# X W waits for the inner hop of the previous graph one block at a time

**Profiler page.** How to read it: one execution, slowest core, us unless ns; L and a number is a source line. 1 busy time by engine, 2 the same in 40 slices (tenths; PEclk the granted TensorE clock), 3 DMA queues, 4 the chain that set the end, 5 groups by cost and what they waited for, 6 DMA issues and landing times.

```text
span 401.5 us, 8201 instructions
## 1 busy us (share of the span) xinstructions
PE 386.6 (96%) x2389; PEld 343.3 (86%) x2389; DVE 329.3 (82%) x891; ACT 294.1 (73%) x669; POOL 310.4 (77%) x493
## 2 busy tenths in 40 slices
PE   8999998999999999999999999999999999999991
PEld 5888997888889989988899899888989998898881
DVE  4587886879888888888889888888898888878865
ACT  3667666658788777787877778888777787877563
POOL 1146687688888888888888888888888888878745
PEclk9999999999999999999999999999999999999998
DMA  7744355536685766777677766866666678441002
GB/s 197 154 87 101 69 130 135 135 74 153 153 155 131 148 147 154 148 159 153 155 148 129 154 157 144 154 156 160 147 138 141 153 122 137 98 115 54 26 29 78
DMA packets 160962, 51.96 MB, mean 129 GB/s; under 512 B 134035, under 2 KB 160148, under 8 KB 160918
## 3 DMA queue, kind: packets, MB, share of 16 engines
q1 hardware_dynamic: 150096, 44.33, 52.4%
q10 hardware_dynamic: 10822, 7.11, 6.7%
HBM read 36.18 MB, written 15.23 MB: 128 GB/s over the span
## 4 chain that ended last, share of the span: by engine, by line
PE 81%; ACT 5%; issue 4%; POOL 4%; DVE 3%; POOLq 2%; ACTq 0%; DVEq 0%
PE vh_ps L1196 30%; PE go_ps L1196 28%; PE u_ps L1196 11%; PE e_ps L1196 10%; ACT x L579 1%; ACT z L506 1%; PE vh_ps L1238 1%; POOLq L339 1%; PE go_ps L1210 1%; DVE et L907 1%; POOL at_lo L331 1%; POOL xw L389 1%; POOL et_lo L331 1%; ACT u_ps L511 1%; PE ta_ps L1205 1%
## 5 line engine op out<-in xcount | busy, mean ns | idle before, releaser
L331 POOL TENSOR_TENSOR v_lo<-v,v_hi 128x512 fp32r<-128x512 f32 x30 | 38.9, 1298 | 13.0 <-ACT v_hi L478 12.7
L331 POOL TENSOR_TENSOR at_lo<-at,at_hi 128x512 fp32r<-128x512 f32 x32 | 41.5, 1298 | 8.0 <-ACT at_hi L478 8.0
L915 DVE SCALAR_TENSOR_TENSOR e_ps<-e_ps,row_inv,xw 128x256 f32<-128x256 f32 x64 | 28.3, 488 | 23.2 <-PE e_ps L1196 22.9
L1196 PE MATMUL vh_ps<-w_lo,xt_hi 128*128 128x512 f32 x128 | 43.5, 421 | 0.2 <-DVE v L988 0.2
L389 POOL TENSOR_TENSOR xw<-xw,bias 128x512 f32<-128x512 f32 x32 | 41.5, 1297 | 2.4 <-ACT xw L516 2.4
L331 POOL TENSOR_TENSOR xt_lo<-xt,xt_hi 128x512 fp32r<-128x512 f32 x30 | 38.8, 1296 | 5.0 <-ACT xt_hi L478 5.0
L579 ACT ACTIVATE x<-y,ln_shift,ln_rstd 128x256 f32<-128x256 f32 x64 | 35.0, 595 | 7.7 <-POOL ln_shift L340 7.7
L331 POOL TENSOR_TENSOR et_lo<-et,et_hi 128x512 fp32r<-128x512 f32 x29 | 37.8, 1302 | 3.3 <-ACT et_hi L478 3.3
L478 ACT ACTIVATE v_hi<-v 128x512 fp32r<-128x512 f32 x32 | 20.2, 631 | 27.4 <-DVE v L988 27.2
L1196 PE MATMUL vh_ps<-w_hi,xt_lo 128*128 128x512 f32 x128 | 39.9, 393 | 0.0
L1196 PE MATMUL vh_ps<-w_hi,xt_hi 128*128 128x512 f32 x128 | 39.8, 392 | 0.0
(11 more groups left out here) (170 smaller groups left out, 1252.1 us busy)
## 6 DMA issues: line engine op xcount, KB each, us to landing
x<-in_x SPq DMA_DIRECT2D x32, 256.0 KB, 2.9
adjs<-in_adj SPq DMA_DIRECT2D x128, 64.0 KB, 3.6
result<-res SPq DMA_DIRECT2D x31, 256.0 KB, 3.0
xs<-in_x SPq DMA_DIRECT2D x120, 64.0 KB, 3.2
x_rows<-x ACTq DMA_DIRECT2D x26, 256.0 KB, 4.8
x1s<-x_rows SPq DMA_DIRECT2D x104, 64.0 KB, 2.8
si_all<-si_rows SPq DMA_DIRECT2D x24, 128.0 KB, 4.2
wk<-in_L_gnn_Wk SPq DMA_DIRECT2D x3, 256.0 KB, 4.0
```

The source lines that it names most:

```text
L331: nc.gpsimd.tensor_tensor(dst, src, hi.bitcast(f32), ALU.subtract).then_inc(finished, 1)
L915: nc.vector.scalar_tensor_tensor(e_ps[:, b], e_ps[:, b], row_inv[:, b:b + 1], xw[:, c % 2, b, D:2 * D], ALU.mult, ALU.add).then_inc(v_h, 1)
L1196: last = nc.tensor.matmul(dst, lh[:, kb, rows], rh[:, kb], start=first, stop=True, skip_group_check=True)
```

**Timings so far.**

| what | value |
|---|---|
| time, median of 3 | 403.52 us (402.81 to 406.05) |
| profiled execution | 403.3 us, its span 401.5 us |
| PE busy | 386.6 us (96%) |
| PEld (weight loads of PE) busy | 343.3 us (86%) |
| DVE busy | 329.3 us (82%) |
| POOL (GpSimd) busy | 310.4 us (77%) |
| ACT (ScalarE) busy | 294.1 us (73%) |
| share of PE in the chain that ended last | 81% |
| L988, DVE, `v<-vh_ps,row_inv,xw`, 64 instructions | 28.0 us, mean 479 ns |
| L1196, PE, `vh_ps<-w_lo,xt_hi`, 128 instructions | 43.5 us, mean 421 ns |
| L1196, PE, `vh_ps<-w_hi,xt_lo` and `w_hi,xt_hi`, 128 each | 39.9 and 39.8 us, mean 393 and 392 ns |

**Task.**

```python
# layer 0, for one graph
Xw = X @ Wv + bv
e  = leaky_relu(sj[None, :] + si[:, None] + ab, 0.2)    # sj, si = Xw @ aw
E  = A * exp(e)
T  = E / (sum(E, -1) + 1e-12)
H  = X @ W0 + T @ X @ W1 + T @ T @ X @ W2 + biases
x1 = layernorm(X + relu(H))
# layer 1
agg = (A @ x1) / max(rowsum(A), 1e-6)
out = layernorm(x1 + relu(concat(x1, agg) @ W.T))
```

**Change tried.**

`inner_hop` signals `v_v` after each of its two instructions rather than once after the second, so `v_v` counts two for each graph. `vh_product` waits for the previous graph's block b right ahead of the six matmuls that write bank b, rather than once for both blocks ahead of all twelve. The two other users of `v_v`, `high_v` on ScalarE and `go_last` at the end, wait for the second block, which is the same point as before.

```diff
             def high_v(c):
                 if here(c):
-                    act.wait_ge(v_v, done(c))
+                    act.wait_ge(v_v, done_block(c, NB - 1))
                     high(v_hi[:], v[:], a_v)
...
                     for b in range(NB):
-                        last = nc.vector.scalar_tensor_tensor(v[:, b], vh_ps[:, b, 0:D], row_inv[:, b:b + 1],
-                                                              xw[:, c % 2, b, 0:D], ALU.mult, ALU.add)
-                    last.then_inc(v_v, 1)
+                        nc.vector.scalar_tensor_tensor(v[:, b], vh_ps[:, b, 0:D], row_inv[:, b:b + 1],
+                                                       xw[:, c % 2, b, 0:D], ALU.mult, ALU.add).then_inc(v_v, 1)
...
             def vh_product(c, blocks=range(NB)):
                 if here(c):
-                    if here(c - 1):
-                        pe.wait_ge(v_v, done(c - 1))
                     for b in blocks:
+                        if here(c - 1):
+                            pe.wait_ge(v_v, done_block(c - 1, b))
                         last = product(vh_ps[:, b], (xt_hi[:, c % 3], xt_lo[:, c % 3]), (w10_hi, w10_lo), b)
...
-                pe.wait_ge(v_v, done(LAST))
+                pe.wait_ge(v_v, done_block(LAST, NB - 1))
                 pe.wait_ge(v_x1t, done(LAST))
```

**Estimate beforehand.** The prediction took TensorE to pace 24 rounds of 11.51 us from about 90 to 358 us, each losing 0.20 us to the wait for block 1. 403.5 - 24 x 0.20 (4.8) = 398.7 us, range 397.3 to 401.5 us.

**After the run.** The edit saved 1.2% of the run time.

| | before | after |
|---|---|---|
| time, median of 4 | 403.16 us (402.31 to 406.05) | 398.45 us (398.42 to 398.79) |
| ratio to before | | 0.9879, 95% interval 0.9849 to 0.991 |
| span of the profiled execution | 401.5 us | 396.6 us |
| PE busy | 386.6 us | 381.5 us |
| DVE, POOL busy | 329.3, 310.4 us | 329.3, 310.4 us |

The kernel is 1.2% faster. VectorE and GpSimd do the same work for the same time; what shrank is TensorE's busy time, by 5.1 us, and ScalarE's by 1.5 us (294.1 to 292.6 us).

A forecast was written before the change was run, and what follows sets the result against it.

The forecast's parts named there:

- The main cause: First weight load of X W in TensorE-paced rounds: waits for block 1 of `v`, losing 0.20 us a round.
- The loss that the page does not book as idle: TensorE weight loads: pairs follow 0.24 us apart; X W's first load, due at 205.23, began at 205.43.
- The slack of block 0: First X W load after the change: block 0 done at 204.98, a quarter of a microsecond before the load is due.
- The second bank: X W's wait for block 1: six matmuls later, some 1.4 us, when `v` has long ended.
- The rival that a wait between the banks breaks the overlap of loads and matmuls: X W: each round pays 0.20 us at both banks, 408.3 us; chance of slower by over 1%: 0.04.
- The other engines follow: Steady rounds: engines busy 73 to 82% keep up at 11.31 us; VectorE's path keeps about 0.2 us of slack.
- The term that was mis-sized: Gain in the steady rounds: 24 x 0.20 = 4.8 us, rounds of 11.31 us instead of 11.51 us.

**Why the prediction was right.**

The prediction was 398.7 us in a range of 397.3 to 401.5 us, with 70% on a gain of over 1%; 398.45 us was measured, a gain of 1.2%.

**The main cause.** In 23 steady rounds, each of which TensorE paces, its first weight load of X W stood behind VectorE's second instruction of `v`, though the matmuls behind that load write the bank that the first instruction had already read. With the wait on block 0 alone the load starts on pace, and a round takes 11.34 us rather than 11.51 us. From the first steady X W to the outer hop behind the last one the two profiled executions differ by 267.62 - 263.37 = 4.25 us. With the signals kept but the wait for both blocks put back, the kernel took 403.06 us, against 402.9 us for the kernel before beside it: all of the gain hangs on what TensorE waits for.

**The loss that the page does not book as idle.** The prediction found the loss in the gap between weight loads, 0.44 us where 0.24 us is the pace, while the page lists no more than 0.2 us of idle time for the X W matmuls, from one wait in the ramp (the rounds up to about 90 us). That reading held. The matmuls of the first pass of X W fell from 43.5 to 40.3 us busy in sum, and those of the other passes stayed. The Trainium skill, "Perfetto Trace Analysis", section "Identifying the Most-Contended Engine", says that matmul busy share is a poor measure of how close TensorE is to its limit, since its instructions are pipelined; the trace agrees, with PE busy 96% both before and after.

**The slack of block 0.** The prediction put block 0 of `v` about 0.25 us ahead of the load that waits for it. In the kernel after it ends at 202.15 + 0.48 = 202.63 and the load starts at 202.87, 0.24 us later. With one more VectorE instruction ahead of block 0, which delayed `v` by 0.34 us, the load came 0.14 us late and rounds took 11.46 us. So 0.34 - 0.14 = 0.20 us of the 0.24 us is usable; the signal takes the rest (a load held by it starts 0.05 us after `v`). That kernel took 402.43 us.

**The second bank.** The prediction said that the wait for block 1 is long satisfied and costs nothing. In the kernel after, the first load for the second bank comes 1.28 us behind the first load of X W (202.87 to 204.15), over a microsecond after `v` is complete. With that same instruction between the blocks, so that block 1 came 0.33 us later, the round stayed at 11.34 us; the kernel took 399.97 us, 1.5 us more than without the instruction, but its profiled execution was only 0.04 us longer in the rounds, and what else it lost (1.1 us in all) lay at the start and the end. The rival that a wait between the banks breaks the overlap of loads and matmuls (408.3 us) fell already with the changed kernel: its X W takes 2.76 us in the chain, with the wait in the middle of it. That the two banks may be told apart at all fits the Trainium skill, "PSUM — Partial Sum Buffer", section "PSUM bank collisions raise a hardware error", by which two engines may be in different banks at a time, but not in the same partitions of one bank. The trace agrees: with the instruction between the blocks, the X W matmuls for bank 0 run from 203.75 us while VectorE works on bank 1 from 203.63 to 204.11 us.

**The other engines follow.** The prediction expected none of them to take over the pace at about 11.31 us. None did: VectorE and GpSimd were busy for 329.3 and 310.4 us both before and after, ScalarE for 294.1 and 292.6 us, and VectorE's idle time ahead of the outer hop's evictions fell from 23.2 to 18.9 us in sum.

**The term that was mis-sized.** The gain was put at 24 x 0.20 = 4.8 us, rounds of 11.31 us. The rounds gave 4.25 us. Both factors were a little too high. Only 23 of the 24 X W were held: before the first of them stand two more weight loads, and in the kernel before it began loading 0.22 us behind the load ahead of it, as in the kernel after (0.21 us); `v` had ended at 90.10 us, 0.09 us earlier. It took 2.78 us of the chain, the 23 X W behind it 2.93 to 2.97 us each. The timeline of the kernel before there, and further down the first load of the outer hop in a steady round:

```profile
89.22 0.88 DVE L988 SCALAR_TENSOR_TENSOR v<-vh_ps,row_inv,xw 128x256 f32<-128x256 f32 x2
...
89.97 0.24 PEld L1234 LDWEIGHTS u_ps<-ident,scores 128*128 128x128 f32 x2
...
90.19 0.30 PEld L1196 LDWEIGHTS vh_ps<-w_lo,xt_hi 128*128 128x128 f32 x2
...
208.07 0.42 PEld L1196 LDWEIGHTS e_ps<-v_lo,et_hi 128*128 128x128 f32 x2
```

and after:

```profile
205.53 0.42 PEld L1195 LDWEIGHTS e_ps<-v_lo,et_hi 128*128 128x128 f32 x2
```

And a late load is not a loss in full: from the first load of X W to the first load of the outer hop behind it passed 2.64 us before (205.43 to 208.07) and 2.66 us after (202.87 to 205.53), so the loads made up 0.02 us of the 0.20 us on the way. 4.25 us over 23 X W is 0.185 us each.

That the time still fell within 0.3 us of the forecast is in part luck. The spans of the profiled executions differ by 401.5 - 396.6 = 4.9 us, of which 0.67 us came ahead of the steady rounds, and nothing behind them (43.43 and 43.45 us). Against 402.9 us, the median of 19 later executions of the kernel before, the gain is 4.45 us.

**The 0.67 us at the start.** By what the traces show it is not the change's. With the wait for both blocks kept everywhere but in the steady rounds, the first steady X W still started at 89.71 us, as early as with the change in full (89.78; before 90.45). The two traces part at 11.07 us, ahead of the first wait that was changed: from there the four transposes of x took 1.05 us before and 0.66 us after. By the second pass of the first X W, still ahead of that wait, they are 0.73 us apart. What set the moment at which TensorE became quick was not tested.

**What to carry to other kernels.**

Where two engines pass a pair of PSUM banks between them, signal and wait for each bank; it pays by about as much as the last signal is late for the first use, here 0.2 us a round of the 0.4 us between the two instructions. On TensorE look for such a loss in the spacing of weight loads, not in its idle time, and take a little off what the loads show, since they catch up. Multiply only by the rounds in which TensorE sets the pace and its load is in fact held, here 23: in the ramp the same edit gave nothing that the first steady round still shows.

**What the runs showed of the hardware.**

At the start of the kernel TensorE is slow, and not for the same time in every profiled execution. At 9.36 to 10.64 us the pairs of 258-column matmuls follow each other 0.43 us apart, against 0.24 us in the steady rounds, although the granted clock is 1.00 in these windows of the profile. In the kernel after, the transposes of x and X W were quick from then on; in the kernel before TensorE became so about a microsecond later:

```profile
11.07 1.05 PE L1205 MATMUL ta_ps<-ident,x 128*128 128x128 f32 x4
11.78 1.17 PE L1196 MATMUL vh_ps<-w_lo,xt_hi 128*128 128x512 f32 x2
12.78 0.63 PE L1196 MATMUL vh_ps<-w_hi,xt_lo 128*128 128x512 f32 x2
```

and after:

```profile
11.07 0.66 PE L1204 MATMUL ta_ps<-ident,x 128*128 128x128 f32 x4
11.49 0.71 PE L1195 MATMUL vh_ps<-w_lo,xt_hi 128*128 128x512 f32 x2
12.05 0.63 PE L1195 MATMUL vh_ps<-w_hi,xt_lo 128*128 128x512 f32 x2
```

By 12.78 and 12.05 us they are 0.73 us apart, and 0.67 us of it is still there at the first steady round. Such a step in the time of one execution is about a sixth of what this change gives in the steady rounds (4.25 us). The Trainium skill, "TensorE: Matmul & The Clock Gate", section "What's actually happening", says that TensorE begins at 1.2 GHz and rises to 2.4 GHz with work, at a moment that varies from run to run. A pace near half at one place and full in the next trace would fit that. But the profile has the granted clock at 1.00, the upper level, in every window from the start to 16 us, so for this case it stays an inference.
